# Second layer: bias of keys and values on VectorE for five of nine token tiles, and new orders on all four engines

## What was changed

Key/value products 0, 2 and 4 (token tiles 0, 1, 4, 5 and 8), those that VectorE reads, lose their bias matmul; VectorE's copies out of PSUM become adds of `kvb`, the bias broadcast to all partitions, already in SBUF. Products 1 and 3 keep the matmul. The order of the products changes (one denominator goes ahead of the MLP products, numerators, norms and states are interleaved), and with it the slot that each product uses. The orders of calls on ScalarE, VectorE and GpSimd change too; `q_softplus`, `k_softplus` and `reciprocal` are split into their two halves so that other calls can stand between them.

```diff
--- before.py
+++ after.py
@@ -997,9 +997,9 @@
 
 
 
-PRODUCTS1 = [("kv", 0), ("kv", 1), ("kv", 2), ("kv", 3), ("kv", 4), ("q", 0), ("q", 1), ("mlp", 0), ("mlp", 1),
-             ("den", 0), ("den", 1), ("num", 0), ("num", 1), ("norm", 0), ("norm", 1),
-             ("state", 0), ("state", 1), ("state", 2)]
+PRODUCTS1 = [("kv", 0), ("kv", 1), ("kv", 2), ("kv", 3), ("kv", 4), ("q", 0), ("q", 1), ("den", 0), ("mlp", 0),
+             ("mlp", 1), ("num", 0), ("den", 1), ("num", 1), ("norm", 0), ("state", 0), ("norm", 1), ("state", 1),
+             ("state", 2)]
 
 
 def products1(b=None):
@@ -1200,11 +1200,12 @@
                 o = to.tile
                 for i, (_, first_, tokens) in enumerate(TILES[2 * u:2 * u + 2]):
                     n = slice(first_, first_ + tokens)
-                    nc.tensor.matmul(o[0:tokens, i * HALF:(i + 1) * HALF], row_pick[:, 0:tokens], kvb_rows[:],
-                                     start=True, stop=False)
+                    if u % 2:
+                        nc.tensor.matmul(o[0:tokens, i * HALF:(i + 1) * HALF], row_pick[:, 0:tokens], kvb_rows[:],
+                                         start=True, stop=False)
                     mm = product(o[0:tokens, i * HALF:(i + 1) * HALF],
                                  [(x1_u[:, k, n], x1_l[:, k, n]) for k in range(CT)],
-                                 [(w_u[:, k, C:], w_l[:, k, C:]) for k in range(CT)], begun=True)
+                                 [(w_u[:, k, C:], w_l[:, k, C:]) for k in range(CT)], begun=u % 2 == 1)
                 mm.then_inc(to.full, 1)
 
             def square_sums(sl, b, t):
@@ -1363,9 +1364,11 @@
                 act.wait_ge(q_clamped, CT * b + t + 1)
                 nc.scalar.activation(q_w[:, t, :], q_w[:, t, :], ACT.Exp, scale=-0.5, bias=unlift[:]).then_inc(q_rn, 1)
 
-            def q_softplus(b, t):
+            def q_exp_(b, t):
                 act.wait_ge(q_n, CT * b + t + 1)
                 nc.scalar.activation(q_w[:, t, :], q_w[:, t, :], ACT.Exp).then_inc(q_exp, 1)
+
+            def q_soft(b, t):
                 act.wait_ge(q_exp, CT * b + t + 1)
                 if needed(CT * b):
                     act.wait_ge(x2_ready, CT * b)
@@ -1386,19 +1389,23 @@
                 act.wait_ge(k_step, 4 * b + 2)
                 nc.scalar.activation(krn[:], kln[:], ACT.Exp, scale=-0.5, bias=unlift[:]).then_inc(k_step, 1)
 
-            def k_softplus(b):
+            def k_exp(b):
                 act.wait_ge(k_rn, 6 * b + 6)
                 nc.scalar.activation(k_w[:], k_w[:], ACT.Exp).then_inc(k_step, 1)
+
+            def k_soft(b):
                 act.wait_ge(k_step, 4 * b + 4)
                 nc.scalar.activation(k_w[:], k_w[:], ACT.Ln, bias=1.0).then_inc(k_s_ready, 1)
 
-            def reciprocal(sl, images, t):
+            def log_den(sl, images, t):
 
                 it = sl["den", t]
                 act.wait_ge(it.full, it.filled)
                 if needed(CT * (images - 1)):
                     act.wait_ge(x2_l_ready, CT * (images - 1))
                 nc.scalar.activation(x2[:, t, :], it.tile[:], ACT.Ln).then_inc(it.free, 1)
+
+            def reciprocal(sl, images, t):
                 it = sl["den", t]
                 act.wait_ge(it.free, it.filled)
                 nc.scalar.activation(x2[:, t, :], x2[:, t, :], ACT.Exp, scale=-1.0).then_inc(rec_ready, 1)
@@ -1436,43 +1443,52 @@
             def image(b, p, sl, first=False, early=False, last=False, nearly=False):
                 copy_kv(sl, b, 1)
                 if not first:
-                    q_softplus(b - 1, 0)
-                    q_softplus(b - 1, 1)
+                    q_exp_(b - 1, 0)
+                    q_soft(b - 1, 0)
+                    q_exp_(b - 1, 1)
+                    q_soft(b - 1, 1)
                 copy_kv(sl, b, 3)
                 k_square(sl, b)
                 q_parts(sl, b, 0)
                 k_rnorm(b)
+                q_parts(sl, b, 1)
                 if not last:
                     begin_conv(b + 1, 1)
-                q_parts(sl, b, 1)
+                if not first:
+                    log_den(sl, b, 0)
+                    reciprocal(sl, b, 0)
+                k_exp(b)
                 if not early:
                     reorder(sl, b - 1, 0)
                     reorder(sl, b - 1, 1)
+                k_soft(b)
                 if not first:
-                    reciprocal(sl, b, 0)
+                    log_den(sl, b, 1)
                     reciprocal(sl, b, 1)
-                k_softplus(b)
                 if not last:
                     upper_x1(b + 1, 1 - p, sl, 0)
                 q_ln_norm(sl, b, 0)
                 if not last:
                     upper_x1(b + 1, 1 - p, sl, 1)
                 q_ln_norm(sl, b, 1)
-                if not first:
-                    upper_x2(b, 0)
-                    upper_x2(b, 1)
                 if not last and not nearly:
                     pad(b + 2, 0)
                     pad(b + 2, 1)
                     begin_conv(b + 2, 0)
+                if not first:
+                    upper_x2(b, 0)
                 q_rnorm(b, 0)
+                if not first:
+                    upper_x2(b, 1)
                 q_rnorm(b, 1)
             for_images(act, image)
             for m in range(CT):
                 reorder(tail1, B - 1, m)
             for t in range(CT):
-                q_softplus(B - 1, t)
+                q_exp_(B - 1, t)
+                q_soft(B - 1, t)
             for t in range(CT):
+                log_den(tail1, B, t)
                 reciprocal(tail1, B, t)
             for t in range(CT):
                 upper_x2(B, t)
@@ -1507,10 +1523,12 @@
                 tiles = list(enumerate(TILES))[2 * u:2 * u + 2]
                 for i, (n, (_, _, tokens)) in enumerate(tiles):
                     at_ = i * HALF
-                    nc.vector.tensor_copy(k_in[0:tokens, n, :], src[0:tokens, at_:at_ + C]).then_inc(k_added, 1)
-                    nc.vector.tensor_copy(
+                    nc.vector.tensor_tensor(k_in[0:tokens, n, :], src[0:tokens, at_:at_ + C], kvb[0:tokens, 0:C],
+                                            ALU.add).then_inc(k_added, 1)
+                    nc.vector.tensor_tensor(
                         v1[0:tokens, n, :, 0:P],
-                        src[0:tokens, at_ + C:at_ + 2 * C].rearrange("p (t d) -> p t d", t=CT)).then_inc(
+                        src[0:tokens, at_ + C:at_ + 2 * C].rearrange("p (t d) -> p t d", t=CT),
+                        kvb[0:tokens, C:2 * C].rearrange("p (t d) -> p t d", t=CT), ALU.add).then_inc(
                             it.free if i == len(tiles) - 1 else v_added, 1)
 
             def split_v(sl, b):
@@ -1614,30 +1632,36 @@
 
             def image(b, p, sl, first=False, early=False, last=False, nearly=False):
                 copy_kv(sl, 0)
-                if not last:
-                    convolve(b + 1, 0, (2, 3))
                 copy_kv(sl, 2)
                 if not last:
-                    convolve(b + 1, 0, (4, 5, 6))
+                    convolve(b + 1, 0, (2, 3, 4))
                 copy_kv(sl, 4)
-                split_v(sl, b)
+                if not last:
+                    convolve(b + 1, 0, (5, 6))
                 k_norms(b)
                 if not last:
                     convolve(b + 1, 0, (7,))
                 k_normalise(b)
                 if not last:
-                    convolve(b + 1, 1, range(6))
+                    convolve(b + 1, 1, (0,))
+                split_v(sl, b)
+                if not last:
+                    convolve(b + 1, 1, (1, 2))
                 if not first:
                     weighted(sl, b, 0)
                 if not last:
-                    convolve(b + 1, 1, (6, 7))
+                    convolve(b + 1, 1, (3, 4, 5))
                 if not first:
                     weighted(sl, b, 1)
+                if not last:
+                    convolve(b + 1, 1, (6, 7))
                 tables(sl, b, 0)
                 tables(sl, b, 1)
+                if not last and not nearly:
+                    convolve(b + 2, 0, (0,))
                 tables(sl, b, 2)
                 if not last and not nearly:
-                    convolve(b + 2, 0, (0, 1))
+                    convolve(b + 2, 0, (1,))
             for_images(dve, image)
             for t in range(CT):
                 weighted(tail1, B, t)
@@ -1727,12 +1751,11 @@
                     lower_x1(b + 1, 1 - p, 1)
                 clamp_q(b, 0)
                 clamp_q(b, 1)
+                normalise_q(b, 0)
+                normalise_q(b, 1)
                 if not first:
                     lower_x2(b, 0)
-                normalise_q(b, 0)
-                if not first:
                     lower_x2(b, 1)
-                normalise_q(b, 1)
             for_images(pool, image)
             for t in range(CT):
                 add_attention(tail1, (B - 1) % 2, t)
```

## What the kernel has to compute

```python
# x: (16, 256, 32, 32); 8 heads of 32 channels; windows of 15x15 pixels, the image padded to 45x45
x = x + depthwise_conv3x3(x, conv_w) + conv_b
xw = windows(pad(x))                       # tokens of each window
q, k, v = split(xw @ wqkv.T + bqkv)        # the bias of keys and values is the matter of this change
q, k = softplus(l2_normalize(q)), softplus(l2_normalize(k))   # by head
kv = einsum('bhnd,bhne->bhde', k, v) * SCALE
ksum = k.sum(tokens) + EPS
out = einsum('bhnd,bhde->bhne', q, kv) / einsum('bhnd,bhd->bhn', q, ksum)
x = x + unwindow(out)
x = x + ((x @ wfc1.T + bfc1) @ wfc2.T + bfc2)   # linear, so the kernel uses one 256x256 product
```

## Baseline

| | us |
|---|---|
| median of 3 runs | 2762.02 (2760.59 to 2762.62) |
| the profiled execution's own time | 2762.79 |
| its span | 2761.1 |
| PE busy in the span | 2609.0 (94%) |
| VectorE (DVE) busy | 1815.1 (66%) |
| ScalarE (ACT) busy | 1992.1 (72%) |
| GpSimd (POOL) busy | 1783.5 (65%) |

### Profiler output for the unedited kernel

How to read it: one execution, slowest core, us unless ns; L and a number is a source line. 1 busy time by engine, 2 the same in 40 slices (tenths; PEclk the granted TensorE clock), 3 DMA queues, 4 the chain that set the end, 5 groups by cost and what they waited for, 6 DMA issues and landing times. The chain is left out here.

```text
span 2761.1 us, 37255 instructions
## 1 busy us (share of the span) xinstructions
PE 2609.0 (94%) x12280; PEld 2101.8 (76%) x12280; DVE 1815.1 (66%) x1894; ACT 1992.1 (72%) x2232; POOL 1783.5 (65%) x781
## 2 busy tenths in 40 slices
PE   6999999999999999999999999994899999999995
PEld 5777787787877878778787787873677777777785
DVE  5666666666666666665756657545877878788751
ACT  4767767777677776777767777672687888878874
POOL 3768778687786877868778687773255363554634
PEclk9999999999999999999999999996999999999998
DMA  3323324232242322423225232222000101101000
GB/s 107 83 64 94 82 61 114 61 96 79 61 118 57 99 76 61 125 50 99 76 61 129 46 99 76 46 77 92 30 33 31 61 30 46 46 30 61 30 31 31
DMA packets 56145, 189.36 MB, mean 69 GB/s; under 512 B 8099, under 2 KB 10406, under 8 KB 56102
## 3 DMA queue, kind: packets, MB, share of 16 engines
q1 hardware_dynamic: 56102, 188.80, 25.3%
HBM read 54.55 MB, written 33.55 MB: 32 GB/s over the span
## 5 line engine op out<-in xcount | busy, mean ns | idle before, releaser
L899 POOL TENSOR_TENSOR p_l<-p_f,p_u 128x1024 fp32r<-128x1024 f32 x512 | 1228.2, 2407 | 411.8 <-ACT p_u L571 410.7
L695 DVE TENSOR_REDUCE neg_max<-slot 128x1 f32<-128x1024 f32 x512 | 611.8, 1219 | 326.5 <-PE slot L383 324.6
L566 ACT ACTIVATE p_f<-slot 128x1024 f32<-128x1024 f32 x512 | 524.7, 1025 | 333.9 <-PE slot L411 329.2
L571 ACT CAST p_u<-p_f 128x1024 fp32r<-128x1024 f32 x512 | 537.8, 1050 | 16.2
L425 PE MATMUL av<-p_u,v_on 128*128 128x512 f32 x1024 | 332.8, 406 | 5.9 <-ACT rec L579 3.4
L409 PE MATMUL slot<-qry,key 128*128 128x512 f32 x1024 | 323.8, 397 | 1.4 <-DVE qry L703 1.4
L430 PE MATMUL av<-p_l,v_on 128*128 128x512 f32 x1024 | 321.5, 395 | 2.6 <-POOL p_l L899 2.6
L427 PE MATMUL av<-p_u,v_lo 128*128 128x512 f32 x1024 | 322.7, 396 | 0.0
L411 PE MATMUL slot<-qry,key 128*128 128x512 f32 x1024 | 320.8, 394 | 0.0
L1497 DVE SCALAR_TENSOR_TENSOR conv<-y_pad,tap,conv 128x1024 f32<-128x1024 f32 x224 | 288.4, 1288 | 36.2 <-ACT conv L1306 27.6
L383 PE MATMUL slot<-key,qry 128*128 128x512 f32 x1024 | 297.6, 395 | 4.7 <-DVE v_lo L687 3.1
(11 more groups left out here) (187 smaller groups left out, 4993.6 us busy)
## 6 DMA issues: line engine op xcount, KB each, us to landing
qry<-qk_u SPq DMA_DIRECT2D x128, 256.0 KB, 4.8
key<-qk_u SPq DMA_DIRECT2D x128, 256.0 KB, 3.7
key<-qk_l SPq DMA_DIRECT2D x64, 256.0 KB, 5.1
qry<-qk_l SPq DMA_DIRECT2D x64, 256.0 KB, 3.7
yt<-in_x SPq DMA_DIRECT2D x16, 1024.0 KB, 4.9
layer_out<-yt SPq DMA_DIRECT2D x16, 1024.0 KB, 4.1
y_in<-layer_out SPq DMA_DIRECT2D x16, 1024.0 KB, 4.8
out<-res SPq DMA_DIRECT2D x16, 1024.0 KB, 4.0
```

The source lines that it names most:

```text
L566: nc.scalar.activation(p_f[:, g % WHOLE_RING, :], src[:], ACT.Exp, scale=SCALE).then_inc(it.free, 1)
L571: nc.scalar.copy(p_u[:, g % RING, :], p_f[:, g % WHOLE_RING, :]).then_inc(p_u_ready, 1)
L695: nc.vector.tensor_reduce(neg_max[:, i:i + 1], src[:], AX.X, ALU.max, negate=True).then_inc(it.free, 1)
L899: nc.gpsimd.tensor_tensor(p_l[:, g % RING, :], p_f[:, g % WHOLE_RING, :], p_u[:, g % RING, :].bitcast(F32), ALU.subtract).then_inc(p_l_rea ...
```

## Measured

Faster: a run takes 1.8% less time than it did.

The changed kernel takes 2712.65 us (median of 4 runs, 2711.74 to 2715.48) against 2762.32 us for the kernel before (median of 4), 49.7 us less: a ratio of 0.9823 with a 95% interval of 0.9807 to 0.9838. It is faster than the whole range of the prediction (2714 to 2758), and nearly twice the forecast gain of 26 us.

A forecast was written before the change was run, and what follows sets the result against it. The prediction took TensorE to bound the second layer. It summed 18.4 us for removed bias matmuls plus 15 us of waits won minus 7 us for new waits to 26 us saved, forecasting 2736 us, range 2714 to 2758.

The forecast's parts named there:

- TensorE set the pace: Second layer: TensorE bounds the kernel, busy 47.83 us of a steady 50, against VectorE's 40.24 and ScalarE's 41.53.
- Removing five bias matmuls is worth 0.23 us each, 18.4 us: Key/value products on TensorE: five bias matmuls fewer per image, 0.23 us each over 16 images, save 18.4 us.
- The orders win half of the waits, 15 us, and lose 7 to new ones: TensorE's waits, 2.1 us per image: half won, 1.0 us over 14 to 16 images, about 15 us, less 7 us.
- the 7 us given back: New TensorE waits, as ScalarE and VectorE are 80% full and every slot hangs on another release: 7 us lost.
- the largest wait: Denominator product waiting for ScalarE to empty the q slot, 10.3 us over ten images: expected to go.
- VectorE's adds, 0.5 us per image: Ten VectorE copies out of PSUM per image become adds, allowed 0.05 us more each, 0.5 us per image.
- The risk on the other side, 2784 us: TensorE waits for weighted numerators or reordered MLP outputs, 2.5 us more per image: 2784 us; chance of slower 0.08.

## Review

### Why the gain was twice the forecast

**Where the sum went wrong.** It had 18.4 us for five bias matmuls per image and 15 - 7 = 8 us for the orders. Measured, the orders alone gave 34.7 us, which is the main cause of the outcome, and the bias 14.5 us on top of them. So the term that failed is that of the orders, too small by 27 us, and the bias term was 4 us too large. The reading that TensorE set the pace hid why: what the waits hung on, and that the bias pays only behind the orders.

**TensorE set the pace: wrong.** I read it from busy shares: 47.83 us of each 50, against 40 and 42 on the next two engines. But 2 us of idle time in each 50 were not slack to be picked up at leisure, they were the mark of a loop. The kernel before was bound by a chain that goes round once per image through GpSimd, ScalarE, VectorE and TensorE. Its chain of waits shows one round, from one weighting of a numerator (2302.28) to the same one of the next image (2351.38), 49.1 us, which is the image's period. The columns are start, duration and instruction:

```profile
2302.28 1.24 DVE x L1581
...
2314.73 5.51 POOL q_w L1694 x2
2320.24 1.26 POOL x_l L1715
...
2322.56 2.42 POOL q_w L1700
2324.98 2.37 POOL x_l L1715
2327.34 2.37 POOL q_w L1700
...
2329.73 1.07 ACT q_w L1368
...
2333.13 2.14 ACT k_w L1381
...
2335.30 2.56 DVE ksq L1530
...
2338.09 1.29 DVE x L1497
...
2340.64 1.10 ACT q_f L1345
...
2342.93 8.43 PE slot L1251 x60
```

TensorE has 8.4 us of that round, the two denominators and the first numerator. The key/value products, from which the change takes work, are not in it. The two `x_l` pieces are the lower parts of x2, 4.8 us of GpSimd ahead of the second normalisation that ScalarE waits for. The profile's page points the same way: in the chain that ended last, GpSimd's share is ahead of TensorE's (11% against 6%).

**Removing five bias matmuls is worth 0.23 us each, 18.4 us: right as work, wrong as time.** TensorE's key/value section did shrink by 1.14 us per image. Yet with the old orders and only the bias moved the kernel took 2759.4 us, a ratio of 0.9997 (0.9988 to 1.0007): the wait for ScalarE's copy of key/value 3, next in line, grew by the same 1.14 us. With the new orders in place the same edit is worth 14.5 us (2727.2 to 2712.65). So of the two halves of the change the bias pays only when the orders have opened the loop. Pricing the matmul by the distance between starts (0.23 us) and not by its shown 0.39 us was right: TensorE's key/value section fell by 1.14 us, five times 0.23. The Trainium skill, in Perfetto Trace Analysis, section Identifying the Most-Contended Engine, says that matmul busy time is no good measure of how close TensorE is to its limit, because pipelined instructions look smaller in a trace; here they look larger, 0.39 us for 0.23. The section takes the busy time of the weight loads instead, and says to optimize the engine with the highest occupancy first. By that count TensorE had 39.35 of 50 us, ScalarE 41.53 and VectorE 40.24. GpSimd, where a swap of two calls gave 21 us, had 24.38, the least of all.

**The orders win half of the waits, 15 us, and lose 7 to new ones: the step that failed.** With the orders alone the kernel took 2727.2 us, 34.7 us less, ratio 0.9877 (0.986 to 0.9893), TensorE busy for 50.00 of 50 us. This is the main cause of the outcome. TensorE waited for other engines in three places: the first denominator for ScalarE to read q, the second q product for ScalarE's copy of key/value 3, and the second state product for ScalarE to read the second norm. All three waits went, not half of them, and no new one of weight came, so the 7 us given back were not lost; neither the half nor the 7 was worked out from a row. Counted whole, at 2.1 us in 16 images, the waits would have come to 34 us. They were also dearer than shown: the trace gives 2.1 us of them per image, but the image got 2.80 us shorter by the orders (49.06 to 46.26). The matmul ahead of a wait ends 0.16 us after the next one would have started (0.39 against 0.23 us), and that does not count as idle time: 0.5 of the missing 0.7 us. The wait for key/value 3, shown as 0.43 us, was worth 0.67.

**Which of the orders.** GpSimd's swap alone, both normalisations of q ahead of the lower parts of x2, gave 21 us of it (2740.7 us, ratio 0.993, 0.9913 to 0.9946), by taking those 4.8 us out of the loop: an image of 47.01 us, and two of the three TensorE waits gone, one of them far from the edit. With the bias added it was 2735.75 us and 46.52 us per image: a loop bound again, one round in 46.56 us, now through VectorE's taps between the key/value adds. The rest down to 45.34 us needs the other three orders. TensorE's and ScalarE's can't be parted: with TensorE's old order of products in the changed kernel it took 2875.9 us, since a denominator then waits 6 us for ScalarE to empty an mlp slot. How the rest splits between ScalarE's, VectorE's and TensorE's orders was not measured.

**What I expected at the largest wait, and what held.** I expected the denominator's wait to go because the product stands in another slot and ScalarE reads q earlier. GpSimd's swap alone removed it with neither of the two. Moving the read alone did remove it too, but took only 0.41 us off the image (2757.4 us, ratio 0.9989, 0.9979 to 0.9999); the wait moved on to the second state product, as VectorE's own run of work was only 0.36 us shorter than the branch that I had cut.

**VectorE's adds, 0.5 us per image: too high, and harmless.** The mean of an add is 419 and 416 ns, against 418 and 415 ns for the copies, 10 of them per image. The Trainium skill, in VectorE: DVE Perf Modes, section Why PSUM operands drop a tier, says that an operand in PSUM caps an fp32 operation at the 1x mode; copy and add taking the same time agrees with that.

**The risk on the other side, 2784 us:** this meant new waits for the weighted numerators or the reordered mlp outputs. Neither came. That risk lay in the orders not fitting each other, as the mixed kernel at 2875.9 us shows.

### What to carry to other kernels

In a software-pipelined kernel, compare the period of one iteration with one round of the chain of waits, from an instruction to the same one an iteration later. If the chain gets round in one period and the busiest engine has only a small part of it, the loop is the bound, even at 96% busy: work taken off outside it turned here into a longer wait, one for one (1.14 us per image), and a swap of two calls on a half-idle engine was worth more (21 us) than the removed work ever was (14.5 us).

Before sizing a cut in the loop, look for the parallel branch: the smallest wait at the point where branches meet (here 0.36 us) is about the most that a cut in one of them gives (here 0.41 us, where 1.2 to 1.9 was expected).

Orders of engines that hand a few buffers round belong together: a kernel with one of them taken away (here 2875.9 us) tells that they fit each other, and not what each is worth.

### What the runs showed of the hardware

In the kernel with mixed orders, one image in three took 60.8 us where the others took 55: during TensorE's 6 us wait the granted clock fell from 1.00 to 0.50 (2.4 to 1.2 GHz) and stayed there over the second denominator and both numerators, while in the image before, where the same wait ended at 2166.70, it was back at 1.00 by 2172; the 40 matmuls of the numerators took 10.7 us instead of 5.5. The columns are those of the windows view, the clock third from the end:

```profile
2218.00:2222.00 4.00, 0.41 (x1) 0.44 (x2) 0.52 (x1) 3.83 (x7) 0.00 (x0) 0.50 0.00 0
2222.00:2226.00 4.00, 4.00 (x16) 3.77 (x15) 0.00 (x0) 3.42 (x6) 0.00 (x0) 0.50 0.42 170
...
2242.00:2246.00 4.00, 4.00 (x30) 3.28 (x29) 0.42 (x1) 3.80 (x8) 2.54 (x2) 1.00 0.00 0
```

TensorE is shown busy for all of 4 us in the second row, with 16 matmuls; in the image before, from 2172 to 2176 us at 1.00, it did 32 of the same size. That accounts for 5 to 6 us in each third image of that kernel's excess. In the steady part before and after the change the clock is 1.00, and it has no part in what was won there.

It has a part in the tail, where TensorE works in short stretches with waits of 6 to 10 us between them. Behind a wait of 6.17 us the last denominators and numerators, 80 matmuls, took 13.1 us in the kernel before and 21.6 us in the profiled execution with q's second read moved, at a granted clock of 0.50 throughout. Those 8.5 us are most of the 10.5 us by which its tail is longer. So whole times can differ by some 10 us for a reason that has nothing to do with the loop, and the period of an image is read without it.
